# Two DMA transposes of 256 KB per batch in place of four of 128 KB

### Which function is being tuned?

```python
y  = layernorm(x)
Q  = relu(y @ Wq.T + bq) * decay;  K = relu(y @ Wk.T + bk) * decay;  V = y @ Wv.T + bv   # 16 heads of 16
KV = einsum('bhnd,bhne->bhde', K, V);  Z = 1 / (Q . sum_n K + 1e-6)
x  = x + ((Q @ KV) * Z) @ Wo.T + bo
y2 = layernorm(x)
# weights are ternary: sign and one scale for each matrix
x  = x + (silu(y2 @ wu.T) * (y2 @ wg.T)) @ wd.T           # wu, wg: 1024x256, wd: 256x1024
```

### Which lines change?

For each part (high, low) SyncE now waits until both halves are written and issues one transpose of the whole part. One semaphore for each part takes the place of two, and the waits of ScalarE, VectorE and TensorE are on it.

```diff
-        y2T_in = [[sem(f"y2T_in{n}{j}") for j in range(2)] for n in range(2)]
+        y2T_in = [sem(f"y2T_in{n}") for n in range(2)]
...
                 for n, ready in enumerate((s_y2_hi, s_y2_lo)):
-                    for j in range(2):
-                        sp.wait_ge(ready, b * 2 + j + 1)
-                        sp.dma_start_transpose(y2T[(b + 1) % 2][n][:, part(j, T)], y2_part[n][:, part(j, SEQ)]).then_inc(y2T_in[n][j], 16)
+                    sp.wait_ge(ready, b * 2 + 2)
+                    sp.dma_start_transpose(y2T[(b + 1) % 2][n], y2_part[n]).then_inc(y2T_in[n], 16)
...
# high_of_y2
                 if b > 1:
-                    act.wait_ge(y2T_in[0][j], 16 * (b - 1))
+                    act.wait_ge(y2T_in[0], 16 * (b - 1))
...
# low_of_y2
                 if b > 1:
-                    dve.wait_ge(y2T_in[1][j], 16 * (b - 1))
+                    dve.wait_ge(y2T_in[1], 16 * (b - 1))
...
# up_or_gate
                 if b and e == 0:
-                    for j in range(2):
-                        pe.wait_ge(y2T_in[0][j], 16 * b)
+                    pe.wait_ge(y2T_in[0], 16 * b)
...
                 if b and e == 0:
-                    for j in range(2):
-                        pe.wait_ge(y2T_in[1][j], 16 * b)
+                    pe.wait_ge(y2T_in[1], 16 * b)
```

### What did one profiled run look like?

The page is one execution under the profiler, slowest core; times in us unless marked ns, Lnnn a source line. Parts: engine busy times, 40 slices in busy tenths (PEclk is TensorE's granted clock), DMA queues, the critical chain, the costliest instruction groups (busy, mean ns, idle before and its releaser), DMA issues.

```text
span 169.3 us, 2720 instructions
## 1 busy us (share of the span) xinstructions
PE 155.8 (92%) x986; PEld 111.5 (66%) x986; DVE 119.4 (71%) x243; ACT 91.6 (54%) x154; POOL 98.2 (58%) x100
## 2 busy tenths in 40 slices
PE   6998587959999999999999999999999997899991
PEld 2687476936678696784587867864877864356571
DVE  0599899949699876955799859564995765533263
ACT  3249728896775637835544639617166163255540
POOL 2489877726994495581965783747944235055500
PEclk9999999999999999999999999999999999999999
DMA  5999960000000000413000001430000004400003
GB/s 140 341 420 426 406 253 1 2 0 4 4 0 0 0 4 0 87 37 128 0 0 2 0 4 34 90 124 0 4 0 0 0 4 93 155 0 2 4 2 124
DMA packets 9566, 12.24 MB, mean 72 GB/s; under 512 B 6864, under 2 KB 6864, under 8 KB 9168
## 3 DMA queue, kind: packets, MB, share of 16 engines
q1 hardware_dynamic: 9552, 12.06, 20.6%
HBM read 8.39 MB, written 2.10 MB: 62 GB/s over the span
## 4 chain that ended last, share of the span: by engine, by line
PE 62%; DVE 21%; POOL 6%; issue 3%; ACT 3%; DMA 1%; DVEq 1%; SPq 1%; POOLq 0%
PE gate L1170 7%; PE down L1183 7%; PE gate L1177 7%; PE down L1184 7%; PE up L1177 6%; PE up L1170 6%; DVE q_ksum L749 3%; DVE qz L764 2%; DVE q_sum L754 2%; PE down L1207 2%; POOL rstd L377 2%; DVE stats L677 2%; DVE den L758 2%; PE bank_a L1131 2%; ACT silu L570 2%
## 5 line engine op out<-in xcount | busy, mean ns | idle before, releaser
L443 POOL TENSOR_TENSOR hid_lo<-hid,hid_hi 128x512 f16<-128x512 f32 x27 | 32.0, 1187 | 36.4 <-ACT hid_hi L577 36.4
L825 DVE SCALAR_TENSOR_TENSOR hid<-silu,hid_scale,gate 128x512 f32<-128x512 f32 x31 | 22.6, 745 | 19.3 <-ACT silu L570 10.0
L570 ACT ACTIVATE silu<-up,up_scale 128x512 f32<-128x512 f32 x32 | 21.7, 688 | 22.6 <-PE up L1177 22.5
L1183 PE MATMUL down<-qdT,hid_hi 128*128 128x256 f16 x128 | 29.3, 274 | 1.0 <-DVE hid_lo L832 0.5
L1184 PE MATMUL down<-qdT,hid_lo 128*128 128x256 f16 x128 | 29.2, 273 | 0.0
L577 ACT CAST hid_hi<-hid 128x512 f16<-128x512 f32 x31 | 18.9, 616 | 11.4 <-DVE hid L825 6.8
L1183 PEld LDWEIGHTS down<-qdT,hid_hi 128*128 128x128 f16 x128 | 12.5, 97 | 5.1 <-POOL hid_lo L443 1.2
L1184 PEld LDWEIGHTS down<-qdT,hid_lo 128*128 128x128 f16 x128 | 12.5, 98 | 2.3
L396 POOL TENSOR_TENSOR y_lo<-y,y_hi 128x512 fp32r<-128x512 f32 x8 | 10.9, 1359 | 4.4 <-ACT y_hi L506 4.4
L377 POOL TENSOR_TENSOR rstd<-var,minus_half 128x4 f32<-128x4 f32 x8 | 8.4, 1053 | 6.8 <-DVE var L688 6.7
L692 DVE TENSOR_SCALAR y<-x_all,mv,rstd 128x256 f32<-128x256 f32 x20 | 9.1, 513 | 4.5 <-POOL rstd L377 4.5
(11 more groups left out here) (211 smaller groups left out, 382.8 us busy)
## 6 DMA issues: line engine op xcount, KB each, us to landing
xT_raw<-in_xT_dram SPq DMA_DIRECT2D x3, 512.0 KB, 13.8
x_all<-in_x_dram SPq DMA_DIRECT2D x3, 512.0 KB, 14.5
out_dram<-x_all SPq DMA_DIRECT2D x3, 512.0 KB, 2.6
wu_raw<-in_w_up_dram SPq DMA_DIRECT2D x1, 1024.0 KB, 7.3
wg_raw<-in_w_gate_dram SPq DMA_DIRECT2D x1, 1024.0 KB, 10.1
wd_raw<-in_w_down_dram SPq DMA_DIRECT2D x1, 1024.0 KB, 13.3
x_all<-in_x_dram SPq DMA_DIRECT2D x2, 256.0 KB, 4.5
wvo_raw<-in_wvo_dram SPq DMA_DIRECT2D x1, 512.0 KB, 8.1
```

The source lines that it names most:

```text
L443: nc.gpsimd.tensor_tensor(hid_lo[:, i], hid[:, i], hid_hi[:, i], ALU.subtract).then_inc(s_hid_lo, 1)
L570: nc.scalar.activation(silu[:, e % 2], up_ps[e % 2][:], ACT.Silu, scale=up_scale[:]).then_inc(s_silu, 1)
L825: nc.vector.scalar_tensor_tensor(hid[:, e % HID_BUFS], silu[:, e % 2], hid_scale[:], gate_ps[e % 2][:], ALU.mult, ALU.mult).then_inc(s_hid, 1)
L1183: mm(ps, hid_hi[:, e % HID_BUFS, tok], qdT[:, e], start=e == 0 and t % 2 == 0, stop=False, skip_group_check=True)
```

### How fast was the old version?

| | |
|---|---|
| time, median of 3 runs (lowest to highest) | 171.57 us (171.16 to 171.6) |
| the profiled execution: time, span | 171.11 us, 169.3 us |
| busy share of the span: PE, DVE, POOL, ACT | 92%, 71%, 58%, 54% |
| chain that ended last: PE, DVE, POOL, DMA, SPq | 62%, 21%, 6%, 1%, 1% |
| transposes: number, from issue to landing | 12, 2.5 us |

### Faster or slower?

Run time stayed within half a per cent, down by 0.49%.

| | before | after |
|---|---|---|
| median of 12 runs | 171.54 us | 170.56 us |
| lowest to highest | 170.9 to 172.39 us | 170.06 to 171.12 us |
| profiled execution: time, span | 171.11 us, 169.3 us | 170.06 us, 168.3 us |

The ratio of the times is 0.9951, with a 95% interval of 0.993 to 0.9972: 0.84 us faster (0.0049 x 171.54), between 0.48 and 1.20 us.

The account below looks back on a forecast made before the run. TensorE was taken to bound the kernel, with only the third boundary tight: the low transpose lands 0.3 us later, or 1.0 us if issues grow in full. Expected between, nearer the first: 171.9 us, range 170.9 to 172.8.

Parts of the forecast that it names:

- Where it acts, at the third boundary alone: Third boundary: TensorE waits 0.63 us for the last low half, a shift reaches the end whole; earlier boundaries have about 3 us slack.
- The first transpose starts about 1 us later: Third boundary, SyncE: the first transpose waits for the second high half, ready at 139.86 us, 1.0 us after today's first issue.
- The size of an issue: SyncE, third boundary: 0.33 us fixed plus 1.88 us growing with size, 2.2 us for 256 KB; 2.54 us if growing in full.
- From issue to landing: Third boundary: 1.2 us from the end of the low transpose's issue to landing, so there at 145.5 in place of 145.18 us.
- The strongest way to the other side: Third boundary: issue time hardly depends on size, low transpose lands near 144.0 to 144.6 us, 170.95 us; chance of faster 0.16.

### Why was the prediction wrong: the issue of a transpose doesn't grow with its size?

At each boundary between two batches SyncE issues the transposes of the high and the low float16 part of y2, which TensorE needs for the first products of the next batch. The main cause of the gain: SyncE needs 1.23 to 1.27 us to issue one DMA transpose, whether it moves 64, 128 or 256 KB. With four transposes of 128 KB the queue was busy for 5.12 us without a gap, and the last low half lay written for 1.18 us before its transpose could start. With two of 256 KB the low transpose starts within 0.05 us of its data, and TensorE's first low product follows the first high one by 0.60 us in place of 1.23 us. With the change at the third boundary alone the kernel took 170.76 us (ratio 0.9956, interval 0.9936 to 0.9976), as with the full change (0.9951, 0.993 to 0.9972); with it at the first two alone it took 171.43 us (1.001, 0.9987 to 1.0032). The 0.63 us at the third boundary lie inside the interval of the measured gain, 0.48 to 1.20 us; the other 0.2 us of its middle, 0.84 us, are assigned to nothing.

Point by point:

- **Where it acts, at the third boundary alone: right.** Only there does TensorE wait for a transpose, 0.63 us, and a shift there reaches the end. The first two have slack: with the change at these two alone the kernel took 171.43 us, as before.
- **The first transpose starts about 1 us later: right, and harmless.** The high transpose can start only when both high halves are written. The product that needs it did not wait: the transpose landed at 139.42 + 3.1 = 142.5 us, and the product started at 143.62 us.
- **The size of an issue: wrong, and this decided the sign.** The prediction took a plain store's 0.33 us as the fixed part of a transpose's issue and let the other 0.94 us grow with the size, which gave 2.2 us for 256 KB. Measured: 1.23 us for 256 KB, 1.27 us for 128 KB and 1.24 us for 64 KB. The last is from the kernel with eight transposes of 64 KB per batch, which took 181.88 us. The issue of a plain store did not tell which part of a transpose's issue is fixed. Two issues take 2.5 us where the prediction had 4.4 us, and 0.3 us slower turned into 0.63 us faster at the boundary.
- **From issue to landing: mis-sized the other way, without effect on the sign.** The prediction added 1.2 us from the end of an issue to landing, whatever the size. A transpose of 256 KB lands 3.1 us after its start, so 1.9 us after the end of its issue; one of 128 KB 2.5 us after its start and one of 64 KB 2.4 us, both 1.2 us after the end. So the transfer does grow between 128 and 256 KB; it eats 0.6 us of the 1.18 us that the earlier start gives.
- **The strongest way to the other side: this is what happened.** An issue time that hardly depends on the size was priced at 170.95 us and stood at the edge of the range, with 0.16 for faster. That price lies inside the interval of the measured time (170.34 to 171.06 us by the ratio); that the median fell 0.39 us below it is not explained. The trace before had one size of transposes, so it could not decide between the two laws, and the range should have had room on both sides. But it had several sizes of plain loads, and their issues leaned to this side. Of 256 KB, 1 MB and 512 KB, in this order (timeline of SyncE, kernel before):

```profile
0.72 0.40 SPq L334 DMA_DIRECT2D wk_raw<-in_wk_dram  x1
...
3.53 0.43 SPq L340 DMA_DIRECT2D wu_raw<-in_w_up_dram  x1
4.00 0.43 SPq L341 DMA_DIRECT2D wvo_raw<-in_wvo_dram  x1
```

Four times the bytes took 0.03 us more here, though other loads of 512 KB and 1 MB took up to 0.71 us. It was a hint for another kind of transfer, not a proof for transposes.

By that rule the issue should grow with the number of tiles; the runs here show none of it between 64 and 256 KB (1.24 and 1.23 us), and the measurement decides for these sizes.

One thing that the profiles of the kernels before and after seem to show is not counted to the cause: at the first boundary the execution after is 0.47 us ahead. The kernel with the change at the first two boundaries alone was 0.41 us ahead there in its profile and not faster over 12 runs (171.43 us), and the one with the change at the third boundary alone was 0.29 us behind there and faster (170.76 us).

### What carries over to other kernels?

Transposes issued back to back by one queue cost it about 1.25 us each here, from 64 to 256 KB and always on 128 partitions, so their number, not their bytes, sets when the last one starts; count the issues between the first ready piece and the last, and merge those in front of the piece that a busy engine waits for. Merging is paid for where the first piece must wait for the second, and in a longer transfer (3.1 against 2.5 us here), so it pays only where the queue is behind its data. With the low part alone made whole, and the high part left in halves, the gain was, within the intervals, that of making both whole (170.72 us, ratio 0.9961). When the trace has only one size of an operation, give both laws, fixed and proportional, their full weight in the range.

### What did the runs show of the hardware?

- The issue of a DMA transpose on SyncE: 1.24, 1.27 and 1.23 us for 64, 128 and 256 KB, against 0.33 to 0.36 us for a plain store of 512 KB (0.58 us with eight transposes of 64 KB ahead of it; no run shows why).
- From issue to landing: 2.4, 2.5 and 3.1 us. Halving a transpose from 128 to 64 KB saves 0.1 us to landing and costs a whole issue.
- In the kernel with eight transposes, after 4.51 us without a product, TensorE's granted clock was 0.59 in the next 3.8 us and then 1.00 again. From there to the end that kernel took 1.5 us longer than the kernel before (25.5 against 24.0 us), which no wait in the profile shows.
